# The last expert stage with routing shares multiplied into the gated values and stationary output weights

## The diff under test

The gated values of a step are kept in five buffers in place of two. The routing shares are split into a high and a low part, turned by PE to lie along the columns (once a stage), and copied to SBUF by ACT. In each step a matmul spreads the expert's share over 128 rows, and DVE multiplies both halves of the gated values with it in place ("weigh", 85 x 1024). The output weights are then stationary: two matmuls of 512 columns, one per half of the hidden width, go to the upper and the lower 64 rows of one bank, and all eight experts add up there. At the end of a block ACT copies the bank, PE adds its two halves with four matmuls ("fold"), and DVE adds the residual in one operation. The shares are first there at step 4, so the weighing starts then, and two steps are weighed in each of steps 5, 6 and 7.

```diff
+        def weighed_by(n):
+            return 0 if n < 4 else min(n, 2 * n - 7)
...
+                nc.gpsimd.tensor_copy(pair_wide.bitcast(F32R), pair_ids[:, :].unsqueeze(2).to_broadcast([32, E3, P])).then_inc(*ph.mark("pairs_spread"))
...
 # ACT, after the Silus of step 4 / of steps 10 and 18, and at the end
+                    if n == 4:
+                        act.wait_ge(*ph.after("shares_psum", 1))
+                        for j in range(NB):
+                            nc.scalar.copy(shares[:, 512 * j:512 * (j + 1)].bitcast(F32R), ps[0:32, 5 + j, :])\
+                                .then_inc(*ph.mark("shares_copied"))
...
+                    act.wait_ge(*ph.after("down_psum", E3 * (j + 1)))
+                    nc.scalar.copy(held[:, 0, 512 * j:512 * (j + 1)], ps[:, 4 + j % 2, :]).then_inc(*ph.mark("halves_copied"))
...
 # PE
+                def share(n):
+                    if n >= 2:
+                        pe.wait_ge(*ph.after("weighed", n - 1))
+                    nc.tensor.matmul(ps[:, 6 + n % 2, :], pair_wide[:, e, :].bitcast(F32R),
+                                     shares[:, 512 * j:512 * (j + 1)].bitcast(F32R), start=True, stop=True).then_inc(*ph.mark("share_psum"))
...
                 def down(n):
-                    pe.wait_ge(*ph.after("gated", 2 * n + 2))
-                    if e == 0 and j > 0:
-                        pe.wait_ge(*ph.after("mixed", 4 * j))
+                    pe.wait_ge(*ph.after("weighed", n + 1))
+                    if e == 0 and j >= 2:
+                        pe.wait_ge(*ph.after("mixed", j - 1))
+                    for c in range(2):
+                        ins = nc.tensor.matmul(ps[D * c:D * c + D, 4 + j % 2, :], K("w2_4")[:, (2 * e + c) * D:(2 * e + c + 1) * D],
+                                               hh[:, n % HELD4, c, :], start=(e == 0), stop=(e == E3 - 1), skip_group_check=True)
+                    ins.then_inc(*ph.mark("down_psum"))
+
+                def fold_halves(j):
+                    pe.wait_ge(*ph.after("halves_copied", j + 1))
                     for t in range(4):
-                        for c in range(2):
-                            ins = nc.tensor.matmul(ps[:, 4 + t, e * D:(e + 1) * D], hh[:, n % 2, c, t * P:(t + 1) * P],
-                                                   K("w2_4")[:, (2 * e + c) * D:(2 * e + c + 1) * D], start=(c == 0), stop=(c == 1))
+                        ins = nc.tensor.matmul(ps[:, 4 + j % 2, t * D:(t + 1) * D], held[:, 0, (4 * j + t) * P:(4 * j + t + 1) * P],
+                                               fold[D][:, :], start=True, stop=True)
...
-                    if n > 0:
-                        down(n - 1)
-                down(NB * E3 - 1)
+                    if n == 4:
+                        turn_shares()
+                    for k in range(weighed_by(n - 1), weighed_by(n)):
+                        share(k)
+                    for k in range(weighed_by(n - 2), weighed_by(n - 1)):
+                        down(k)
+                    if n % E3 == 3 and n > E3:
+                        fold_halves(n // E3 - 1)
...
 # DVE
+                def weigh(n):
+                    dve.wait_ge(*ph.after("share_psum", n + 1))
+                    held4 = hh[:, n % HELD4, :, :]
+                    nc.vector.tensor_tensor(held4, held4, ps[0:HC3, 6 + n % 2, :].unsqueeze(1).to_broadcast([HC3, 2, 512]), ALU.mult)\
+                        .then_inc(*ph.mark("weighed"))
...
-                    for t in range(4):
-                        tt = 4 * j + t
-                        link(nc.vector.tensor_tensor(moe_w.rearrange("p (e d) -> p e d", e=E3),
-                                                     ps[:, 4 + t, :].rearrange("p (e d) -> p e d", e=E3),
-                                                     bc(wt4[:, tt, :], [P, E3, D]), ALU.mult))
-                        link(nc.vector.tensor_reduce(sq[:, tt, :], moe_w.rearrange("p (e d) -> p d e", e=E3), AX.X, ALU.add))
-                        nc.vector.tensor_tensor(res[:, tt, :], sq[:, tt, :], y[:, tt, :], ALU.add).then_inc(*ph.mark("mixed"))
+                    nc.vector.tensor_tensor(res[:, ts, :], ps[:, 4 + j % 2, 0:4 * D].rearrange("p (t d) -> p t d", d=D), y[:, ts, :], ALU.add)\
+                        .then_inc(*ph.mark("mixed"))
...
+                    for k in range(weighed_by(n - 1), weighed_by(n)):
+                        weigh(k)
                     if n < 4:
                         router(n)
-                    if n % E3 == 0 and n > 0:
+                    if n % E3 == 4 and n > E3:
                         mix(n // E3 - 1)
```

More of the change, by code:

```diff
@@ L39 @@
 TOPK = 64
+HELD4 = 5
 PASSES = 4
@@ L106 @@
         "ctx_written": 6},
[L107 to L110, removed]
+    "moe4": {"weighted": 2, "pairs_spread": 1, "xt_copied": 6, "squared": 2, "root_ready": 1, "high_ready": 3,
+        "exp_out": 1, "silu_ready": 48, "shares_copied": 3, "halves_copied": 3, "xt_psum": 6, "proj_psum": 2,
+        "logit_psum": 1, "gate_psum": 48, "up_psum": 48, "shares_psum": 1, "share_psum": 24, "down_psum": 24,
+        "folded_psum": 3, "centred": 2, "vec_step": 29, "var_ready": 1, "normed": 2, "low_ready": 3, "exp_in": 1,
+        "gated": 48, "parts_ready": 1, "weighed": 24, "mixed": 3},
 }
@@ L273, in build @@
         minus_low = sb("minus_low", [P, 2])
+        pair_ids = sb("pair_ids", [32, E3])
         rinv = sb("rinv", [P, 48])
@@ L326, in build @@
         sg = big[0:HC3, 0:1024].rearrange("p (s n) -> p s n", s=2)
-        hh = big[0:HC3, 1024:1024 + 2048].rearrange("p (s c n) -> p s c n", s=2, c=2)
-        moe_w = big[:, 4096:4096 + 512]
+        hh = big[0:HC3, 1024:1024 + 1024 * HELD4].rearrange("p (s c n) -> p s c n", s=HELD4, c=2)
+        two_parts = sq[:, 0:T // 2, :].rearrange("p t d -> p (t d)").rearrange("p (t c) -> p t c", c=32)
+        shares = q_more[0:32, 0, :]
+        pair_wide = k_stack[0:32, 1, 0:E3 * P].rearrange("p (e c) -> p e c", c=P)
         xx = big[:, 4608:4608 + T * P].rearrange("p (t r d) -> p t r d", r=2, d=D)
@@ L1647, in _, with copy_halves @@
                 nc.scalar.activation(lg[:, 1, :], lg[:, 0, :], ACT.Exp).then_inc(*ph.mark("exp_out"))
[L1648 to L1652, removed]
+                def copy_halves(j):
+                    act.wait_ge(*ph.after("down_psum", E3 * (j + 1)))
+                    nc.scalar.copy(held[:, 0, 512 * j:512 * (j + 1)], ps[:, 4 + j % 2, :]).then_inc(*ph.mark("halves_copied"))
+                for n in range(NB * E3):
+                    if n % E3 == 2 and n > E3:
+                        copy_halves(n // E3 - 1)
+                    for i in (2 * n, 2 * n + 1):
+                        act.wait_ge(*ph.after("gate_psum", i + 1))
+                        if i >= 2:
+                            act.wait_ge(*ph.after("gated", i - 1))
+                        nc.scalar.activation(sg[:, i % 2, :], ps[0:HC3, 2 * (i % 2), :], ACT.Silu).then_inc(*ph.mark("silu_ready"))
+                    if n == 4:
[3 more added lines that the diff above has]
+                                .then_inc(*ph.mark("shares_copied"))
+                copy_halves(NB - 1)
                 ph.leave(act)
@@ L1899, in _, with turn_shares @@
                 ins.then_inc(*ph.mark("logit_psum"))
+                def turn_shares():
+                    pe.wait_ge(*ph.after("parts_ready", 1))
+                    for t in range(T):
+                        ins = nc.tensor.transpose(ps[0:32, 5 + t // 4, (t % 4) * P:(t % 4 + 1) * P], two_parts[:, t, :], ident)
+                    ins.then_inc(*ph.mark("shares_psum"))
+                def share(n):
+                    j, e = n // E3, n % E3
+                    if n == 0:
+                        pe.wait_ge(*ph.after("shares_copied", NB))
+                        pe.wait_ge(*ph.after("pairs_spread", 1))
+                    if n >= 2:
+                        pe.wait_ge(*ph.after("weighed", n - 1))
+                    nc.tensor.matmul(ps[:, 6 + n % 2, :], pair_wide[:, e, :].bitcast(F32R),
+                                     shares[:, 512 * j:512 * (j + 1)].bitcast(F32R), start=True, stop=True).then_inc(*ph.mark("share_psum"))
@@ L1901, in down @@
                 def down(n):
                     j, e = n // E3, n % E3
-                    pe.wait_ge(*ph.after("gated", 2 * n + 2))
-                    if n == 0:
-                        pe.wait_ge(*ph.after("exp_in", 1))
-                    if e == 0 and j > 0:
-                        pe.wait_ge(*ph.after("mixed", 4 * j))
+                    pe.wait_ge(*ph.after("weighed", n + 1))
+                    if e == 0 and j >= 2:
+                        pe.wait_ge(*ph.after("mixed", j - 1))
@@ L1913, in down @@
-                    ins.then_inc(*ph.mark("down_psum"))
+                        ins = nc.tensor.matmul(ps[:, 4 + j % 2, t * D:(t + 1) * D], held[:, 0, (4 * j + t) * P:(4 * j + t + 1) * P],
+                                               fold[D][:, :], start=True, stop=True)
```

(44 more changed lines are left out.)

## The program it belongs to

```python
probs = softmax(flat @ router_w.T)
tp, ti = top_k(probs, 2)
tp = tp / (sum(tp) + 1e-09)
weights = sum(tp[..., None] * one_hot(ti, 8), axis=1)
out = zeros_like(flat)
for e in range(8):
    hh = silu(flat @ w1[e].T) * (flat @ w3[e].T)          # hidden width 170
    out = out + weights[:, e:e + 1] * (hh @ w2[e].T)      # back to 64
return x + out
```

## The kernel as it stood

| what | value |
|---|---|
| time, median of three runs | 4546.33 us (4545.92 to 4553.45) |
| profiled execution: its time, its span | 4556.06 us, 4554.2 us |
| PE, DVE, ACT busy over the span | 83%, 58%, 53% |
| last expert stage: first gate matmul | at 4435.6 us |
| last expert stage: last output matmuls | start 4539.51 us, 3.68 us for 32 entries |
| mix of one token tile on DVE (multiply, sum, add) | 0.68 + 1.01 + 0.23 us |
| gating multiply on DVE, 85 x 512 | 683 ns each |
| Silu on ACT, 85 x 512 | 593 ns each |
| router on DVE in the last stage | 20 operations of 0.17 to 0.26 us |
| fp32 matmul, 128 x 128 weights, 512 columns (layer three's experts) | two entries of 592 ns |

### Profiler output for the unedited kernel

One profiled execution on the slowest core, in us unless ns is written; L12 is line 12 of the kernel. 1 busy time (PEld: TensorE's weight loads), 2 busy tenths in 40 slices (PEclk: granted clock), 3 DMA queues, 4 the chain that ended last, 5 costly groups with the idle time before them and its releaser, 6 DMA issues. The chain is left out here.

```text
span 4554.2 us, 72523 instructions
## 1 busy us (share of the span) xinstructions
PE 3782.4 (83%) x28004; PEld 2762.2 (61%) x28004; DVE 2640.4 (58%) x5800; ACT 2405.8 (53%) x4223; POOL 197.1 (4%) x480
## 2 busy tenths in 40 slices
PE   7887876889888874798888786798888886798887
PEld 6665644568565643486657563486656563486656
DVE  5556748465545749455544657555545658455545
ACT  4454757466342656365452459365452559365452
POOL 0000000000100000000100000000100000000100
PEclk9998988999888986899898898899898898899898
DMA  3000000000000000000000000000000000000000
GB/s 105 3 3 0 2 20 1 1 1 2 1 1 5 1 19 1 1 2 1 1 1 1 5 19 2 1 2 1 1 1 1 5 1 1 1 2 1 1 1 4
DMA packets 28793, 25.24 MB, mean 6 GB/s; under 512 B 10630, under 2 KB 27014, under 8 KB 28042
## 3 DMA queue, kind: packets, MB, share of 16 engines
q1 hardware_dynamic: 28442, 20.60, 1.7%
HBM read 19.02 MB, written 1.57 MB: 5 GB/s over the span
## 5 line engine op out<-in xcount | busy, mean ns | idle before, releaser
L756 ACT ACTIVATE big<-ps,negmax 128x1024 f32<-128x1024 f32 (+1 forms) x672 | 600.1, 900 | 195.9 <-DVE negmax L789 195.9
L742 ACT COPY big<-ps 128x512 f32<-128x512 f32 x864 | 468.9, 591 | 303.9 <-PE ps L683 300.3
L789 DVE TENSOR_REDUCE negmax<-ps 128x1 f32<-128x1536 f32 x336 | 589.9, 1757 | 34.8 <-PE ps L655 18.3
L683 PE MATMUL ps<-cst,big 128*128 128x128 f32 x4032 | 501.1, 274 | 35.0 <-ACT big L756 34.8
L683 PEld LDWEIGHTS ps<-cst,big 128*128 128x128 f32 x4032 | 443.3, 140 | 51.5 <-ACT big L756 44.5
L456 PE MATMUL ps<-cst 128*128 128x512 f32 x592 | 313.2, 687 | 89.2 <-issue 40.8
L1280 DVE TENSOR_REDUCE row_max<-ps 128x1 f32<-128x512 f32 (+3 forms) x384 | 221.4, 590 | 185.4 <-PE ps L1134 91.9
L699 PE MATMUL ps<-big,v 128*32 128x128 f32 (+1 forms) x8064 | 321.9, 277 | 8.1 <-DVE ctxt L1300 6.0
L1652 ACT ACTIVATE big<-ps 85x512 f32<-85x512 f32 x192 | 113.4, 593 | 309.1 <-PE ps L1927 309.1
L699 PEld LDWEIGHTS ps<-big,v 128*32 128x32 f32 (+1 forms) x8064 | 233.5, 113 | 63.2 <-ACT big L742 53.8
L456 PEld LDWEIGHTS ps<-cst 128*128 128x128 f32 x592 | 126.5, 221 | 239.1 <-issue 199.7
(11 more groups left out here) (426 smaller groups left out, 7347.6 us busy)
## 6 DMA issues: line engine op xcount, KB each, us to landing
rw<-in_w_route SPq DMA_DIRECT2D x128, 64.5 KB, 1.9
cst<-in_consts SPq DMA_DIRECT2D x1, 1994.0 KB, 16.3
cst<-in_consts SPq DMA_DIRECT2D x2, 768.0 KB, 23.1
out_dram<-res SPq DMA_DIRECT2D x4, 384.0 KB, 2.8
experts_in<-in_consts SPq DMA_DIRECT2D x1, 1360.0 KB, 28.1
qup<-in_patches SPq DMA_DIRECT2D x4, 260.0 KB
hall<-in_pe_low SPq DMA_DIRECT2D x2, 384.0 KB, 10.0
hall<-in_pe_up SPq DMA_DIRECT2D x2, 384.0 KB, 11.4
```

The source lines that it names most:

```text
L683: ins = nc.tensor.transpose(turned_bank(kind, u, g)[:, i * P:(i + 1) * P], prob[:, slot_of(kind, u), (4 * g + i) * P:(4 * g + i + 1) * P], ...
L742: copy(pt[:, slot_of(kind, u), g, 0:n], turned_bank(kind, u, g)[:, 0:n]).then_inc(*ph.mark(copier(kind, g)))
L756: nc.scalar.activation(prob[:, slot_of(kind, u), cols], src[:, cols], ACT.Exp, bias=bias, accum_out=part_sum[:, u, k:k + 1]).then_inc(*ph. ...
L789: nc.vector.tensor_reduce(negmax[:, u:u + 1], flat[:, 0:n], AX.X, ALU.max, negate=True)\
```

## Timing with the edit

The edit saved 1.3% of the run time.

The changed kernel takes 4488.36 us (median of four runs, 4480.96 to 4494.39) beside 4549.76 us before (4545.92 to 4553.45): 61 us less, a ratio of 0.9866 with a 95% interval of 0.9853 to 0.9879.

What follows compares the result with a forecast made beforehand. PE was taken to bound the stage: 78 us for 24 steps, plus 5.5 for first steps, 5 for turning and folds and 5 for the tail, made 93.5, saving 87 us over four stages: 4460 us, range 4425 to 4510.

Steps and rivals of the forecast that it cites:

- The main cause: Block ends inside a stage: PE waits 6.1 us for the mix, then a half-pace step; some 19 us a stage, removed.
- The tail: End of each stage: a chain of weigh, output matmuls, copy, fold and add, put at 5 us.
- the start: Each stage: 5.5 us added for first steps with DVE busy on the router, 5 for turning the shares and the folds.
- The half pace that the prediction named as a danger for the first steps: First five steps of a stage: PE's gaps bring half pace, 10 us more; part of the strongest way to slower.
- The strips overlap: Output matmuls of a step: four entries in two strips take 1.0 to 1.3 us, from four 32-column strips overlapping about threefold.
- the danger that the prediction named, strips that do not overlap: Output matmuls: without overlap a step takes 4 us; with first-step half pace, stage 120, kernel 4565 us; slower had chance 0.05.
- The share: Matmul in each step, priced at 0.24 us as one entry of eight, within a step near 3.25 us.
- the last of the sum: From stage to kernel: a stage of 93.5 us saves 22 us, taken as 87 us over four stages.

## Afterwards

### Why the prediction was right, and where it was wrong

The forecast was 4460 us (4425 to 4510). The kernel takes 4488.36, inside the range; the forecast had the right direction and went 28 us too far.

**The main cause was named and it is shown.** The kernel gets quicker because DVE's weighing and summing of the eight expert results at each block's end (8 us) no longer stops PE. In the last stage before, PE idled 6.1 us at each of two block ends and then ran a step at half the pace; the 17.8 us around the first one had a mean granted clock of 0.71. After, thirteen steps across both block ends ran without a gap at a clock of 1.00. The proof is the kernel before with only that work cut to one addition a block (it leaves out the weighing and the sum) and every matmul left as it was: 4447.55 us, 98 less than before, with stages of 89 to 91 us where they took 115 to 126 in two profiles of before.

**The tail was sized well, the start 2.5 us too high.** The chain at the stage's end was put at 5 us behind the last step and took 5.2 (with 3.445 us a step, the mean of the thirteen less their two folds). The busy router, the turning of the shares and the folds (the matmuls that add a bank's two halves) were put at 10.5 us together and took 8.0: 6.2 more than plain steps in the first ten of the 24, and 1.8 for the two folds inside the stage. The half pace that the prediction named as a danger for the first steps did come in three of the eight stages in two profiles: these took 98.4 to 100.5 us in place of 95.9, and in one the first ten steps had a mean clock of 0.82 and took 45.3 us, where they otherwise had 0.96 and 40.7.

**The strips overlap, as forecast, though the row behind it was misread.** The output matmuls of a step, which go to the upper and the lower 64 rows of one bank, were put at 1.0 to 1.3 us and hold PE for 1.01; with both halves in one strip they held it for 1.86, and that kernel took 4582.78 us (4554.58 in its quickest run). So the danger that the prediction named, strips that do not overlap, was the right one to fear. The Trainium skill's page "TensorEngine Tiling (Array Packing)", section "Theoretical Speedup", has up to 2 times for a small dimension of 64 or less; the 1.84 agrees. The forecast took 40 ns an entry for 32-column strips, but that was a mean over two shapes. Kept apart, the trace of the kernel before has these groups (entries, then busy us and the mean ns of one, then idle us):

```profile
L699 PE MATMUL ps<-big,v 128*32 128x128 f32 x6912 | 248.4, 277 | 6.0 <-DVE ctxt L1300 6.0
...
L699 PE MATMUL ps<-big,v 128*64 128x128 f32 x1152 | 73.5, 277 | 2.2 <-DVE h L1296 2.2
```

Busy time over entries is 36 ns for 32 columns and 64 for 64 columns, the strip width of the change, beside 124 for the full width. So the trace of before had the price: four entries with four times the columns would take 1.02 us by it, as an estimate.

**The share was mis-sized.** This matmul, which spreads an expert's routing shares over 128 rows, was priced by its columns, 0.24 us, one of eight entries of gate and up. It took 0.43, and gate and up ahead of it rose from 1.91 to 2.02, so that a plain step is 3.46 us and not 3.25, some 5 us a stage. With the same matmul on 128 rows in place of 32 the step fell to 3.26 and the kernel to 4468.68 us, with the same waits for semaphores and four times the rows: the price was that of the 32-row shape between matmuls of 128 rows, and not work. It lies 0.09 us ahead of the share's start and 0.11 at the share itself. The Trainium skill states that a change of the tiling mode drains TensorE ("TensorEngine Tiling (Array Packing)", section "Key Properties"), and the two runs fit that, at about 0.2 us a step; the drain itself is not shown.

**The step that failed is the last of the sum, from the stage to the kernel.** The saving of one stage, 22 us, was taken four times and the rest of the kernel left as it was. 22 a stage is what the first two profiles have, 476.4 us in the four stages before and 388.2 after, though the terms met it in part by luck: the stages after took 95.9 us and once 100.5, not 93.5, and two of the four before took 122.8, not the 115.4 of the one that was read. What the prediction did not ask is whether the other layers, whose code is the same, keep their time. They took 21 us more in the profile after, and 11 to 23 more in all five profiles of kernels with a short mix than in the two of the kernel before (4075.8 and 4077.9). The second profiles of both kernels have 472.1 and 390.6 us in the stages and 4075.8 and 4094.9 in the rest: 81.5 less and 19.1 more, 62 in all, close to the 61 of the medians. Take the whole stretch between the third and the fourth stage, before and after (columns: window, length, busy time and entries of PE, PEld, DVE, ACT and POOL, clock, DMA share, GB/s):

```profile
3530.38:4435.61 905.23, 759.82 (x5778) 541.83 (x5779) 533.59 (x1220) 520.93 (x911) 46.91 (x107) 0.91 0.01 2
```

```profile
3470.21:4388.23 918.02, 772.89 (x5778) 552.36 (x5779) 534.45 (x1219) 521.28 (x911) 47.83 (x108) 0.90 0.01 2
```

The same 5,778 entries keep PE busy for 13.1 us more, as much as the 12.8 us by which the stretch got longer. With the entries matched in order, 10.5 of the 12.8 us are lost between 156 and 305 us behind the third stage. The place is seen in windows of equal distance from that stage's end, at the start of the third layer's attention. Before:

```profile
3725.40:3740.40 15.00, 11.20 (x81) 8.11 (x82) 9.40 (x21) 5.72 (x11) 4.92 (x2) 0.89 0.00 1
3740.40:3755.40 15.00, 11.46 (x63) 6.89 (x61) 5.45 (x33) 6.16 (x7) 2.26 (x1) 1.00 0.00 1
```

After:

```profile
3665.20:3680.20 15.00, 11.17 (x52) 8.80 (x51) 9.00 (x20) 5.37 (x10) 4.70 (x2) 0.71 0.00 0
3680.20:3695.20 15.00, 14.57 (x78) 12.11 (x78) 3.27 (x14) 0.58 (x1) 1.63 (x1) 0.50 0.00 1
```

The clock, the third number from the end, is 0.89 and 1.00 before and 0.71 and 0.50 after: PE ran a whole stretch at 1.2 GHz there. That unchanged code lost the time is shown. Why it does is not settled. It cannot be the change's own buffers or instructions alone, as the kernel with nothing but a shorter weighing and sum had a rest 13 to 15 us longer too, in its one profile. That the moment at which a pass (one sequence's way through all layers) comes decides it fits this, but no run shows it. In the direct trial, the kernel before with each pass begun 2 us later, the median rose by 18 us, while its one profile showed the old rest and the added work; and there the 2 us were caught up before the place was reached.

### What to carry to other kernels

In this kernel a wait that stopped PE was paid twice, 6.1 us as idle time and some 3 at half pace behind it, so shortening the work that PE waits for can be worth more than making PE's own work cheaper: here the new output matmuls, share included, saved 0.16 us a step, and the wait 9 us each time. Before a narrow helper matmul is set between wide ones, try it in their shape where its spare rows can be filled with zeros: that was worth 0.20 us a step here. A mean over several shapes is to be taken apart before a price is read from it. And a gain that is summed up for one stage holds for that stage; here the rest of the kernel, at a clock that falls to 0.50 in places, took 11 to 23 us back.

### What the runs showed of the hardware that was not expected

A matmul on 32 rows between matmuls on 128 rows cost 0.20 us a step more than the same one on 128 rows (3.46 and 3.26 us), 18.5 us in the kernel. Unchanged layers took 4075.8 and 4077.9 us in two profiles of one kernel and 4089.0 to 4099.2 in five of its relatives, with the granted clock at 0.50 in stretches where the other had 1.00.
